# A reassembly kernel on one core: blend strips of 16 rows in channel halves, scan tiles loaded through two queues

### What is the reference?

```python
compressed = jnp.einsum('bchw,oc->bohw', x, w_comp)                    # 256 -> 64 channels
logits = lax.conv_general_dilated(compressed, w_gen, (1, 1), 'SAME', ...) + b_gen   # 64 -> 9
kw = jax.nn.softmax(logits, axis=1)
kw = kw.reshape(B, H, W, K, K) * _hamming2d()
kw = kw / (kw.sum(axis=(-1, -2), keepdims=True) + 1e-08)
xp = jnp.pad(x, ((0, 0), (0, 0), (pad, pad), (pad, pad)), mode='reflect')
for i in range(K):
    for j in range(K):
        agg = agg + xp[:, :, i:i + H, j:j + W] * kw[:, i * K + j][:, None]
return x + (x - agg)
```

### What does the change do?

A blend goes over 16 strips of 16 rows, each worked as two units, one for each half of the channels; there are 32 units an image, as there were 32 strips. A block is 16 rows x 8 columns, and its multiply yields 18 rows x 6 columns. A unit has 43 blocks in 11 groups of four at most. The band of a group is spread and masked once for both halves and kept in a ring of 13; spreads are issued ten steps ahead. An x load moves runs of 4 rows (4 KB) where it moved 2 rows (2 KB), and a store 8 rows of one channel half where it stored 4 rows of both. The overlap of two rows is added every 16 rows. Two rows of a unit are added by the next unit of the same half, which comes two units later, and there are three output buffers. The blend's loops are written out. Refining goes in six chunks an image (it was four), with up to four of its pieces in a unit (three before). The scan's tile is loaded with one channel half from SyncE and one from ScalarE.

```diff
-ZC = 14
+ZC = 6
 IC = ZC + 2
 BLOCKS_W = -(-W // ZC)
-GROUP = 3
+GROUP = 4
 GROUPS = -(-BLOCKS_W // GROUP)
 GROUP_COLS = GROUP * ZC
-LAST_COLS = W - (GROUPS - 1) * GROUP_COLS
-SR = TILE_ROWS
+SR = 2 * TILE_ROWS
 OR = SR + 2
 STRIPS = H // SR
+HALVES = STRIPS * CH
+STRIP_STEPS = CH * GROUPS
+STEPS = STRIPS * STRIP_STEPS
 KW_PITCH = W
+KW_TAIL = 8
 PARTS = 3
 KW_PLANES = PARTS * KK
 KW_SPLIT = ((0, 16), (16, KW_PLANES))
 PAD = 16
-XW = PAD + CH * SR * W + PAD
+XW = PAD + CH * TILE_ROWS * W + PAD
 QUARTERS = 4
 Q = P // QUARTERS
 QROWS = SR // QUARTERS
+GS = P // Q
 OUT_BANKS = 4
 OUT_BUFS = 3
 RING = 4
-KW_BUFS = 4
-KW_AHEAD = KW_BUFS - 1
-LOOP_STRIPS = SLOTS * OUT_BUFS
-STORES_OF = [len(range(b, STRIPS, OUT_BUFS)) for b in range(OUT_BUFS)]
-IMAGE_GROUPS = STRIPS * GROUPS
-HALF_GROUPS = 3
-CARRIES = 2 * (STRIPS - 1)
+BANDS = 13
+SPREAD_LEAD = 10
+KW_BUFS = 2
+HALF_GROUPS = 6
 STORE_PARTS = 2
-
-
-CHUNK_COLS = [9 * ZC, W - 9 * ZC]
+CHUNK_COLS = [14 * ZC, 14 * ZC, W - 28 * ZC]
...
-    kw = [sb(f"kw_strip{b}", [P, OR, KW_PITCH], bf16) for b in range(KW_BUFS)]
-    shared = sb("shared", [P, RING * GROUP * C])
-    turned = [shared[:, r * GROUP * C:(r + 1) * GROUP * C].rearrange("p (b c) -> p b c", c=C) for r in range(RING)]
-    band = [sb(f"band{t}", [P, GROUP, OR, ZC]) for t in range(RING)]
-    out_rows = [sb(f"out_rows{b}", [P, CH, OR, W]) for b in range(OUT_BUFS)]
+    kw = [sb(f"kw_strip{b}", [P, OR * KW_PITCH + KW_TAIL], bf16) for b in range(KW_BUFS)]
+    shared = sb("shared", [P, max(RING * GROUP * P, 4 * W + WH * UNIT_ROWS * JK)])
+    turned = [shared[:, r * GROUP * P:(r + 1) * GROUP * P].rearrange("p (b c) -> p b c", c=P) for r in range(RING)]
+    band = [sb(f"band{t}", [P, GROUP, OR, ZC]) for t in range(BANDS)]
+    out_rows = [sb(f"out_rows{b}", [P, OR, W]) for b in range(OUT_BUFS)]
...
+    def spread_at(x, follows, leads):
+
+        if x < SPREAD_LEAD and not follows:
+            return (0, x + 2) if x + 2 < GROUPS else None
+        n, k = divmod(x + STRIP_STEPS - SPREAD_LEAD, STRIP_STEPS)
+        return (n, k // 2) if k % 2 == 0 and (n < STRIPS or leads) else None
+
...
+    def store_rows(queue, img, u, part):
+
+        n, c = divmod(u, CH)
+        lo = SR // 2 if part else 1 if n == 0 else 0
+        hi = SR // 2 if not part else SR + 1 if n == STRIPS - 1 else SR
+        buf = (img * HALVES + u) % OUT_BUFS
+        dst = bass.AP(out.tensor, (img * C + c * P) * (H * W) + (n * SR - 1 + lo) * W,
+                      [[H * W, P], [1, (hi - lo) * W]])
+        queue.dma_start(dst, out_rows[buf][:, lo:hi, :].rearrange("p y w -> p (y w)")).then_inc(stored[buf], 16)
+
+    def load_quarters(queue, img, u, quarters):
+
+        n, c = divmod(u, CH)
         src = x[bass.ds(img, 1)].rearrange("n (g k) h w -> k g (n h w)", k=Q)
         for q in quarters:
-            at = m * (LOOP_STRIPS * SR * W) + (j * SR + q * QROWS) * W
-            queue.dma_start(strips_in[j % SLOTS][q * Q:(q + 1) * Q], src[:, :, bass.ds(at, QROWS * W)])\
-                .then_inc(strip_in[j % SLOTS], 16)
+            at = (n * SR + q * QROWS) * W
+            queue.dma_start(strips_in[u % SLOTS][q * Q:(q + 1) * Q], src[:, c * GS:(c + 1) * GS, at:at + QROWS * W])\
+                .then_inc(strip_in[u % SLOTS], 16)
+
+    def load_tile(queue, img, it, q, halves):
+
+        src = x[bass.ds(img, 1)].rearrange("n (c p) h w -> p c (n h) w", c=CH)
+        for c in halves:
+            queue.dma_start(tiles[q][:, c], src[:, c, bass.ds((it * SLOTS + q) * TILE_ROWS, TILE_ROWS), :])\
+                .then_inc(tile_in[q], 16)
 
...
-                    load_tile(img, it, q)
+                    load_tile(nc.sync, img, it, q, [0])
             if after[0] == "blend":
-                for j in range(KW_AHEAD):
-                    first_kw(after[1], j)
+                for n in range(KW_BUFS):
+                    load_kw(after[1], n)
...
+        def blend(img, before, after):
+
+            for u in range(HALVES):
+                n, c = divmod(u, CH)
+                if c == 0 and (n + KW_BUFS < STRIPS or after[0] == "blend"):
+                    sp.wait_ge(spreaded, band_of(img, n + 1))
+                    load_kw(*((img, n + KW_BUFS) if n + KW_BUFS < STRIPS else (after[1], n + KW_BUFS - STRIPS)))
+                if u + SLOTS < HALVES or after[0] == "blend":
+                    sp.wait_ge(collected, step_of(img, u + 1))
+                    load_quarters(nc.sync, *((img, u + SLOTS) if u + SLOTS < HALVES else (after[1], u + SLOTS - HALVES)),
+                                  range(QUARTERS // 2))
                 elif after[0] == "scan":
-                    sp.wait_ge(turned_up, group(img, s + 1))
-                    enter_scan(after[1], j % SLOTS)
...
+        def spread(img, n, t):
+
+            s = band_of(img, n, t)
+            strip = s // GROUPS
             if t == 0:
+                pe.wait_ge(kw_in[strip % KW_BUFS], (strip // KW_BUFS + 1) * 16 * len(KW_SPLIT))
+            if s > 1:
+                pe.wait_ge(banded, s - 1)
+            src = bass.AP(kw[strip % KW_BUFS], t * GROUP_COLS,
+                          [[OR * KW_PITCH + KW_TAIL, P], [ZC, blocks_of(t)], [KW_PITCH, OR], [1, ZC]])
+            nc.tensor.matmul(spread_ps[s % 2][:, 0:blocks_of(t) * OR * ZC].rearrange("p (b y z) -> p b y z", y=OR, z=ZC),
+                             spread_sb[:, n % STRIPS * SR % K, :], src,
+                             start=True, stop=True, skip_group_check=True).then_inc(spreaded, 1)
+
+        def multiply(img, u, t):
+
+            g = step_of(img, u, t)
+            s = band_of(img, u // CH, t)
             pe.wait_ge(turned_up, g + 1)
-            pe.wait_ge(banded, g + 1 + SPREADS_BEFORE)
-            for c in range(CH):
-                pe.wait_ge(collected, 2 * g + c + 1)
-                o = blend_ps[(2 * (j * GROUPS + t) + c) % OUT_BANKS][:, 0:OR * GROUP_COLS].rearrange(
-                    "p (y z) -> p y z", y=OR)
-                for b, cols in enumerate(blocks_of(t)):
-                    last = nc.tensor.matmul(
-                        o[:, :, b * ZC:b * ZC + cols], turned[r][:, b, c * P:(c + 1) * P],
-                        band[r][:, b, :, 0:cols], start=True, stop=True, skip_group_check=True)
-                last.then_inc(blended, 1)
-
-        def blend(img, after, finish):
-            if finish is not None:
-                shift(finish, UNITS - 1)
+            pe.wait_ge(banded, s + 1)
+            if g >= OUT_BANKS:
+                pe.wait_ge(collected, g - OUT_BANKS + 1)
+            o = blend_ps[g % OUT_BANKS][:, 0:OR * GROUP_COLS].rearrange("p (y z) -> p y z", y=OR)
+            for b in range(blocks_of(t)):
+                last = nc.tensor.matmul(
+                    o[:, :, b * ZC:(b + 1) * ZC], turned[g % RING][:, b, :],
+                    band[s % BANDS][:, b, :, :], start=True, stop=True, skip_group_check=True)
+            last.then_inc(blended, 1)
+
...
+            for x in range(STEPS):
+                wanted = spread_at(x, follows, leads)
+                if wanted is not None:
+                    spread(img, *wanted)
+                multiply(img, *divmod(x, GROUPS))
...
+                if k % 2 and ahead is not None:
+                    load_tile(act, *ahead, k // 2, [1])
+                if k % 2 and strips is not None:
+                    load_quarters(act, strips, k // 2, range(QUARTERS // 2, QUARTERS))
...
+        def collect(img, u, t):
+
+            g = step_of(img, u, t)
+            unit = img * HALVES + u
+            buf = unit % OUT_BUFS
+            if unit >= OUT_BUFS:
+                if t == 0:
+                    act.wait_ge(stored[buf], STORE_PARTS * 16 * (unit // OUT_BUFS))
+                if t in (0, HALF_GROUPS) and (unit - OUT_BUFS) % HALVES < HALVES - CH:
+                    act.wait_ge(carried, carries(unit - OUT_BUFS + CH, int(t > 0)))
+            act.wait_ge(blended, g + 1)
             cols = cols_of(t)
-            buf = j % OUT_BUFS
-            reused = img > 0 or not in_first(m) or j >= OUT_BUFS
-            if t == 0 and reused:
-                act.wait_ge(stored[buf], STORE_PARTS * 16 * (img * STORES_OF[buf] + m * (LOOP_STRIPS // OUT_BUFS) + j // OUT_BUFS))
-            if reused and t in (0, HALF_GROUPS):
-                part = int(t > 0)
-                if not in_first(m) or j >= OUT_BUFS:
-                    act.wait_ge(carried, CARRIES_BEFORE + img * CARRIES + m * (2 * LOOP_STRIPS) + (2 * (j - OUT_BUFS) + part + 1))
-                elif j == (STRIPS - 2) % OUT_BUFS:
-                    act.wait_ge(carried, CARRIES_BEFORE + (img - 1) * CARRIES + (2 * (STRIPS - 2) + part + 1))
-            for c in range(CH):
-                act.wait_ge(blended, BLENDS_BEFORE + 2 * g + c + 1)
-                nc.scalar.copy(
-                    out_rows[buf][:, c, :, t * GROUP_COLS:t * GROUP_COLS + cols],
-                    blend_ps[(2 * (j * GROUPS + t) + c) % OUT_BANKS][:, 0:OR * GROUP_COLS].rearrange(
```

(197 more changed lines are left out.)

130 lines of the change are left out of this document (23 added, 107 removed).

### What does the profiler show before the change?

One profiled execution on the slowest core, in us unless ns is written; L12 is line 12 of the kernel. 1 busy time (PEld: TensorE's weight loads), 2 busy tenths in 40 slices (PEclk: granted clock), 3 DMA queues, 4 the chain that ended last, 5 costly groups with the idle time before them and its releaser, 6 DMA issues. The chain is left out here.

```text
span 2337.8 us, 47211 instructions
## 1 busy us (share of the span) xinstructions
PE 2172.8 (93%) x15040; PEld 1740.4 (74%) x15040; DVE 1479.3 (63%) x2651; ACT 986.2 (42%) x2145; POOL 1414.4 (61%) x1368
## 2 busy tenths in 40 slices
PE   8999999999899899999989889888889998998998
PEld 3555555555598899945569889788788897998997
DVE  1333434444687788723467777676767786887886
ACT  1222222222255555612235445445445564565565
POOL 1000499969879873439608994871989994343333
PEclk9999999999899999999999989999999999999999
DMA  9999999999899999999989999999999999999998
GB/s 388 353 343 352 363 362 364 375 344 367 271 362 377 394 358 412 415 423 376 354 269 361 373 399 321 316 371 354 353 358 409 383 397 382 376 412 403 375 412 324
DMA packets 273419, 859.26 MB, mean 368 GB/s; under 512 B 25520, under 2 KB 35360, under 8 KB 240448
## 3 DMA queue, kind: packets, MB, share of 16 engines
q1 hardware_dynamic: 114112, 420.88, 48.5%
q0 software_dynamic: 78720, 292.09, 32.1%
q10 hardware_dynamic: 80384, 143.68, 18.0%
HBM read 564.49 MB, written 292.03 MB: 366 GB/s over the span
## 5 line engine op out<-in xcount | busy, mean ns | idle before, releaser
L515 PE MATMUL bank<-band,shared 128*128 128x140 f32 x9728 | 1327.7, 288 | 101.5 <-ACT out_rows L618 94.3
L515 PEld LDWEIGHTS bank<-band,shared 128*128 128x128 f32 x9728 | 1300.4, 195 | 137.5 <-ACT out_rows L618 78.8
L618 ACT COPY out_rows<-bank 128x420 f32<-128x420 f32 (+1 forms) x1792 | 790.6, 468 | 710.8 <-PE bank L515 442.7
L767 DVE STREAM_TRANSPOSE shared<-x_rows 128x768 f32<-128x768 f32 (+1 forms) x896 | 794.6, 887 | 0.2 <-issue 0.2
L754 DVE TENSOR_TENSOR band<-bank,const_sb 128x420 f32<-128x420 f32 x768 | 439.2, 572 | 318.7 <-PE bank L500 293.6
L411 PE MATMUL bank<-x_rows,comp_sb 128*64 128x512 f32 x2048 | 497.9, 607 | 13.3 <-DMA x_rows<-x 12.9
L308 POOL DMA_DIRECT2D out<-out_rows x256 | 191.3, 747 | 368.5 <-ACT out_rows L618 314.3
L944 POOL TENSOR_TENSOR out_rows<-out_rows 128x504 f32<-128x504 f32 x248 | 318.5, 1284 | 148.8 <-ACT out_rows L618 141.8
L573 ACT COPY shared<-bank 128x512 f32<-128x512 f32 x256 | 149.7, 585 | 595.2 <-PE bank L411 580.1
L875 POOL TENSOR_TENSOR norm<-norm,const_sb 128x16 f32<-128x16 f32 (+3 forms) x128 | 372.9, 2913 | 7.0
L425 PEld LDWEIGHTS bank<-gen_sb,shared 128*128 128x128 f32 x2048 | 250.2, 191 | 163.3 <-issue 144.4
(11 more groups left out here) (47 smaller groups left out, 790.9 us busy)
## 6 DMA issues: line engine op xcount, KB each, us to landing
x_rows<-x SPq DMA_DIRECT2D x256, 1024.0 KB, 7.9
out<-out_rows POOLq DMA_DIRECT2D x248, 1024.0 KB, 13.7
x_rows<-x SPq DMA_DIRECT2D x256, 512.0 KB, 13.5
x_rows<-x ACTq DMA_DIRECT2D x256, 512.0 KB, 11.2
kw_strip<-coefs SPq DMA_DIRECT2D x120, 80.0 KB
planes<-map_rows ACTq DMA_DIRECT2D x96, 96.0 KB, 6.6
kw_strip<-coefs SPq DMA_DIRECT2D x120, 55.0 KB
out<-out_rows POOLq DMA_DIRECT2D x4, 1280.0 KB, 13.9
```

The source lines that it names most:

```text
L515: last = nc.tensor.matmul(o[:, :, b * ZC:b * ZC + cols], turned[r][:, b, c * P:(c + 1) * P], band[r][:, b, :, 0:cols], start=True, stop=Tr ...
L618: nc.scalar.copy(out_rows[buf][:, c, :, t * GROUP_COLS:t * GROUP_COLS + cols], blend_ps[(2 * (j * GROUPS + t) + c) % OUT_BANKS][:, 0:OR * ...
L767: nc.vector.transpose(turned[(j * GROUPS + t) % RING][:, 0:n].rearrange("p b c -> p (b c)"), bass.AP(x_rows[j % SLOTS], PAD + t * GROUP_CO ...
```

### How fast was the old version?

| | |
|---|---|
| time, median of 3 runs | 2339.7 us (2334.26 to 2346.26) |
| the profiled execution, its span | 2339.57 us, 2337.8 us |
| mean granted TensorE clock | 0.970 of full speed |
| busy TensorE, its weight loads | 2172.8 us (93%), 1740.4 us (74%) |
| busy VectorE, ScalarE, GpSimd | 1479.3 us (63%), 986.2 us (42%), 1414.4 us (61%) |
| moved by DMA | 859.26 MB, 368 GB/s over the span, DMA engines over 90% busy in all but two of 40 slices |
| blend multiplies (L515), 9728 instructions | 1327.7 us busy, 101.5 us idle before them |
| transposes (L767), 896 | 794.6 us busy, mean 887 ns |
| full masks (L754), 768 | 439.2 us busy, mean 572 ns |
| collects (L618), 1792 | 790.6 us busy, mean 468 ns |
| carries (L944), 248 | 318.5 us busy, mean 1284 ns |

### What happened to the run time?

Change in run time: +2.6%.

The changed kernel takes 2402.44 us (median of 4 runs, 2394.56 to 2404.55) against 2337.95 us for the kernel before: 1.0265 times as long, 95% interval 1.0227 to 1.0302.

What follows compares the result with a forecast made beforehand. The prediction took no single engine to bound the blends alone, with transfers and the waits and lower clock they bring costing the difference. 128 units at 0.6 us less, scans unchanged, gave 77 us less: 2265 us, between 2185 and 2360.

Steps and rivals of the forecast that it cites:

- 77 us for stalls that larger packets were to remove: In the blends: 128 units, each 0.6 us shorter through fewer stalls, make 77 us less.
- doubling the packets saves about 95 us of transfer time: In the x loads: doubling the runs of 268 MB saves about 95 us of transfer time, part of it in stalls.
- A unit was to fall from 12.0 to 11.4 us: In the blends: the average unit takes 11.4 us, where a strip took 12.0 us.
- Stalls were to become fewer: In the blends: the gain comes from fewer stalls, through larger packets and fewer instruction waits in written-out loops.
- The scans were to be unchanged: In the scans: they keep their about 800 us, since TensorE is full in them.
- TensorE's sum: In a blend's unit: TensorE's work takes 10.7 us against 10.2 before, so TensorE gains nothing.
- VectorE's part of a unit: In a blend's unit: transposes 7.5 us against 6.2, masks about 3.1 against 3.6; in sum 10.6 against 9.8.
- The strongest way to the other side: In the blends: stalls stay in proportion through ScalarE's carry waits; 12.6 us a unit, about 2415 us; slower had chance 0.23.

### Why was the prediction wrong?

The forecast was 2265 us, some 75 us less than before; the kernel takes 2402 us, 64 us more. The main cause of the loss isn't the new blend but the two parts that came with it: refining in six chunks an image instead of four, and the scan's tiles loaded half by SyncE and half by ScalarE. With both put back and the new blend kept, the kernel takes 2344.05 us, 1.0026 times the kernel before (1.0008 to 1.0044), against 1.0265 with them. Singly, going back to four chunks takes off 41 us and going back to one queue 23 us; together they take off 58 us. So two steps failed: the sum had 77 us for stalls that larger packets were to remove, which as a whole came to nothing, and it had nothing for the two side parts.

- **The step that failed: doubling the packets saves about 95 us of transfer time.** The forecast read 21.3 bytes a ns from the queue with the 2 KB runs of x and 24.3 from the store queue with 4 KB runs, and put the difference down to size. With 4 KB runs and the side parts put back, ScalarE's x queue had 47616 packets instead of 80384 for the same 143.68 MB, at 17.7% of 2341.3 us instead of 18.0% of 2337.8 us. By single packets of the traces, a quarter's packet of 2 KB took 95 ns before and one of 4 KB 189 ns in the changed kernel: 21.5 and 21.7 bytes a ns. A 4 KB packet of the output stores took 162 ns before, 25.3 bytes a ns: at the same size, the rate belonged to the kind of transfer. All packets of quarters took 778.9 us of the 16 engines before, 774.2 us in the changed kernel and 757.4 us with the new blend alone, so 5 and 21 us less and not 95.
- **A unit was to fall from 12.0 to 11.4 us.** Both ends were off. The scans take 843 us and not 800 (630.7 until blend 0 and 212.2 for scan 3), so a strip took 1494.9 / 128 = 11.7 us. With the new blend alone a unit takes 1498.5 / 128 = 11.7 us. With it all, it takes 12.0 us.
- **Stalls were to become fewer, and they did, but no more than TensorE's work grew.** With the new blend alone TensorE is idle for 39 us less than before (125.6 us of the span against 165.0) and busy for 43 us more (2215.7 against 2172.8). ScalarE's waits for output stores fell from 162.5 to 48.9 us, and its waits for carries rose from 17.9 to 185.5 us. Whether the new blend would gain if TensorE's work stayed at 10.2 us a unit was not tried without the side parts.
- **The scans were to be unchanged, since TensorE is full in them.** They are full only as long as x comes in time. With the tiles over two queues the squeeze, the scan's first matmul on x, waited 32.7 us for x instead of 12.9. Two of the waits, 5.97 and 6.14 us, follow a burst of coefficient stores, and in the stretch with the second TensorE's granted clock was 0.66. With one queue the waits are 13.2 us, though DMA moves only 63 GB/s in a burst there too. Three tiles in four are issued by both engines within 0.1 us. Of the fourth ScalarE issues its half 3.9 to 4.5 us later, since its copies and stores of the weight planes come first (492.10 us against SyncE's 488.23, 359.17 against 354.68), and that is the case ahead of both long waits. This isn't all: of the next two tiles in either case, issued by both at the same moment, the halves landed 9 to 11 us apart (issued at 360.56 us, SyncE's landed at 372.65 us and ScalarE's at 383.55), where the median of all 93 tiles issued so is 2.0 us. Which of the two, the late issue or the sharing of the DMA engines between two queues, costs how much was not isolated. The Trainium skill ("DMA: Bandwidth & Descriptors", Issuing engines are not separate DMA queues) says that transfers started by different engines run on the same 16 DMA engines and that starting them from several saves only issuing time. The traces agree that there was nothing to gain, and show a loss of 23 us.
- **Refining was not in the sum.** The same columns in six chunks instead of four mean 158 steps an image instead of 120, and 192 coefficient stores instead of 128, whose elements are 168 or 176 bytes where they were 252 or 260. GpSimd is busy for it 94 us more (1306.2 us against 1211.9 with four chunks). This made GpSimd late at blend 0: its first output stores went out at 695 us instead of 641, ScalarE stood 25 us, and blend 0 took 391 us instead of 360. With four chunks the stores went out at 655 us and the blend took 365 us. The coefficient stores also took more of the DMA engines: the packets of 4160 to 4284 bytes, which are most of them, took 61.1 us of all 16 instead of 47.4 (sums over the traces). In the scans before blend 0, after the first 20 us, the least that was moved in ten us is 58 to 146 GB/s in the four kernels with six chunks and 190 to 209 GB/s in the four with four. How much of that is the width of the elements isn't clear: a packet took 360 ns in the mean with elements of 168 bytes and 248 with 176 (changed kernel), 249 with 252 and 292 with 260 (before). The same page of the Trainium skill (Specifications) names 512 bytes as the least transfer for full rate; this fits, since these packets moved 11.7 to 17.2 bytes a ns and the 4 KB packets of the output stores 25.3.
- **TensorE's sum was right and isn't the cause of the loss.** Sixteen weight loads took 1.97 us, 0.123 us each (forecast 0.121), so TensorE's part of a unit did grow from 10.2 to 10.7 us. Giving that back in the changed kernel (41 of 43 blocks multiplied) gained 6 us, no more than the runs spread, and adding it to the kernel before (two multiplies done twice) cost 11 us, where 128 times the difference is over 60. The clock hides part of both: in the blends TensorE ran at its lower level for 180 us instead of 132 in the first case and for 97 us instead of 127 in the second, worth about 24 and 15 us of its work. VectorE's part of a unit came to 10.3 us of busy time, where the forecast had 10.6.
- **The strongest way to the other side** gave 2415 us, near the measured time, by another mechanism: ScalarE's waits for the carry of the unit just before. Those waits are 69.6 us in the changed kernel and 185.5 us in the one with the side parts put back, which is 58 us faster. The number was close by accident.

Left open: why the last blend, with nothing refined beside it, takes 363 us instead of 348. Taking TensorE work out left it at 363, so it isn't that alone; VectorE's 10.3 us a unit and the DMA engines, whose share is 1.02 in the stretches before its end, are both near. Open too is why six chunks and two queues cost the old blend 100 us and the new one 58. The kernel with six chunks in the old blend but one queue was not tried.

### What carries over to other kernels?

When a change has one large part and some small ones that make room for it or ride along, price the small ones first: how many more steps and how much narrower stores the smaller buffers mean, and who waits when the helper engine is late at a stage's start. A rate read from one queue must not be moved to another; compare packets of two sizes in the same kind of transfer. An engine that is 100% busy in a stage is full only while its loads keep ahead, so look at what bursts of small stores do to them. And when a change takes stalls away but adds work to the engine that is nearly full, weigh the two against each other: here they came out even.

### What did the runs show of the hardware?

- Quarters of x loaded from DRAM took nearly the same time per byte in packets of 2 KB and 4 KB: 95 ns before, 189 ns in the changed kernel and 184 to 186 ns with the new blend alone. Output stores took 162 ns for 4 KB and 322 ns for 8 KB, 25.3 and 25.5 bytes a ns. Whole tiles in one queue took 335 ns for 8 KB, 24.5 bytes a ns; these load in the scans, with no output stores beside them, so what makes them faster than the quarters isn't told apart.
- A burst of stores with elements of 168 bytes held the DMA engines 98% to 100% busy at 63 to 67 GB/s for ten us; in the next ten us they moved 363 and 386 GB/s.
- In such a burst the two halves of a tile, issued at the same moment by SyncE and ScalarE, landed 9 to 11 us apart, where the median of all tiles issued so is 2.0 us.
- TensorE's weight load and matmul of f32 took 0.123 us a pair with 108 columns and 0.131 us with 140: a quarter fewer columns save a sixteenth of the time.
